# TensorE's factorisation iterations as a loop on the engine

## The diff under test

TensorE's first correlations and sums stay as they were. The 24 iterations that follow are a loop that TensorE itself counts; ScalarE and VectorE are still written out. A wait in the loop can't name a value that grows with i, so each waits for 1 and, in the same instruction, takes the semaphore down by 1. That holds for the `hn`, `nu` and `hp` semaphores, twelve waits in each pass. The waits after the loop are for 1.

```diff
--- before.py
+++ after.py
@@ -1003,15 +1003,19 @@
                                               stop=(n == len(NEAR) - 1), skip_group_check=True)
                 return mm
 
-            def reconstruct(i, j, part):
+            def arrived(name):
+
+                pe.wait_ge(S[name], 1).then_inc(S[name], -1)
+
+            def reconstruct(j, part):
                 tag = ("four", "two")[part] + str(j)
-                pe.wait_ge(S["hn_" + tag], i)
+                arrived("hn_" + tag)
                 reconstruction(j, part).then_inc(S["rec_" + tag], 1)
 
-            def correlate(i, j, part):
+            def correlate(j, part):
 
                 tag = ("four", "two")[part] + str(j)
-                pe.wait_ge(S["nu_" + tag], i + 1)
+                arrived("nu_" + tag)
                 for n, (dy, dx) in enumerate(NEAR):
                     for g in PART_GROUPS[part]:
                         (c, to), (q, h) = FACTOR_PLACE[g], RATIO_PLACE[g]
@@ -1020,9 +1024,9 @@
                                               stop=(n == len(NEAR) - 1), skip_group_check=True)
                 mm.then_inc(S["cv_" + tag], 1)
 
-            def factor_sums(i, j, part):
-
-                pe.wait_ge(S["hp_" + ("four", "two")[part] + str(j)], i + 1)
+            def factor_sums(j, part):
+
+                arrived("hp_" + ("four", "two")[part] + str(j))
                 for c in range(PARTS[part].start, PARTS[part].stop):
                     for quarter in range(4):
                         rows = slice(quarter * PCH, quarter * PCH + PCH)
@@ -1093,23 +1097,26 @@
             put_input(0)
             put_input(1)
             keep_busy(6, 7)
-            for i in range(ITERS):
-                if i:
-                    for part in range(2):
-                        for j in range(IMGS):
-                            reconstruct(i, j, part)
+            def correlations():
                 for part in range(2):
                     for j in range(IMGS):
-                        correlate(i, j, part)
+                        correlate(j, part)
                 for j in range(IMGS):
-                    factor_sums(i, j, 0)
-                    factor_sums(i, j, 1)
+                    factor_sums(j, 0)
+                    factor_sums(j, 1)
+
+            correlations()
+            with pe.Fori(0, ITERS - 1):
+                for part in range(2):
+                    for j in range(IMGS):
+                        reconstruct(j, part)
+                correlations()
 
 
             pe.wait_ge(S["k_fold"], 1)
             for h in range(IMGS):
-                pe.wait_ge(S[f"hn_four{h}"], ITERS)
-                pe.wait_ge(S[f"hn_two{h}"], ITERS)
+                pe.wait_ge(S[f"hn_four{h}"], 1)
+                pe.wait_ge(S[f"hn_two{h}"], 1)
                 for s, (row, col) in enumerate(PIXELS):
                     for c in range(PAIRS):
                         mm = nc.tensor.matmul(parity(bank[BACK[h]][c * PCH:c * PCH + PCH, 0:PIX].unsqueeze(1), 0, row, col), back(s),
```

## What the kernel has to compute

```python
x = x / jnp.maximum(x.sum(axis=1, keepdims=True), EPS)
h = jnp.full((x.shape[0], cout, x.shape[2], x.shape[3]), 1.0 / cout, x.dtype)

def step(h, _):
    recon = conv2d(h, wt, HEADS)          # 3x3, grouped
    nu = x / jnp.maximum(recon, EPS)
    h = h * conv2d(nu, wp, HEADS)         # 3x3, grouped
    h = h / jnp.maximum(h.sum(axis=1, keepdims=True), EPS)
    return (h, None)
h, _ = lax.scan(step, h, None, length=ITERS)
```

## Where the time went without the edit

| | |
|---|---|
| time, median of 3 (lowest, highest) | 240.82 us (239.93, 242.89) |
| profiled execution, its own time / span of its slowest core | 243.74 / 242.0 us |
| TensorE matmul / weight load / VectorE / ScalarE busy | 203.9 / 168.0 / 144.2 / 99.6 us |
| TensorE matmuls, weight loads | 6534, 6534 |
| instruction queue q8 | 51 packets, 0.84 MB |
| mean granted TensorE clock, slowest core | 0.972 |
| first L484 of three iterations in a row starts at | 149.95, 157.10, 163.87 us |

### One profiled run, no edit

One profiled execution on the slowest core, in us unless ns is written; L12 is line 12 of the kernel. 1 busy time (PEld: TensorE's weight loads), 2 busy tenths in 40 slices (PEclk: granted clock), 3 DMA queues, 4 the chain that ended last, 5 costly groups with the idle time before them and its releaser, 6 DMA issues.

```text
span 242.0 us, 14232 instructions; the slowest of 8 cores (235.4 to 242.0 us)
## 1 busy us (share of the span) xinstructions
PE 203.9 (84%) x6534; PEld 168.0 (69%) x6534; DVE 144.2 (60%) x606; ACT 99.6 (41%) x359; POOL 11.3 (5%) x23
## 2 busy tenths in 40 slices
PE   6899999997896888788887788898787798888885
PEld 4446589776685777677776676777676677677654
DVE  1859775446665665666665567566565666666521
ACT  3276571431434443343444334344442343444172
POOL 4341400000000000000000000000000000000000
PEclk9659999999999999999999999999999999999979
DMA  5900000000000000000000000000000000000001
GB/s 104 300 35 3 4 0 4 0 3 3 5 5 4 5 3 5 3 5 7 5 4 5 3 5 5 4 5 3 5 5 3 7 7 3 5 5 3 7 0 33
DMA packets 1532, 3.76 MB, mean 16 GB/s; under 512 B 288, under 2 KB 800, under 8 KB 1472
## 3 DMA queue, kind: packets, MB, share of 16 engines
q1 hardware_dynamic: 1472, 2.85, 4.5%
HBM read 2.65 MB, written 0.20 MB: 12 GB/s over the span
## 4 chain that ended last, share of the span: by engine, by line
PE 58%; DVE 21%; ACT 11%; issue 6%; DMA 2%; DVEq 0%; SPq 0%
PE image L1019 21%; PE image L1002 10%; PE sums L1030 6%; DVE nf L793 5%; DVE rt L781 5%; DVE ru L786 4%; DVE hf L812 3%; ACT ry L480 3%; PE sums L857 3%; ACT ry L478 3%; ACT sums L486 2%; ACT sums L484 2%; PE image L1051 2%; DMA wqkv<-in_wqkv 2%; PE image L895 2%
## 5 line engine op out<-in xcount | busy, mean ns | idle before, releaser
L1019 PE MATMUL image<-nf,band 64*64 64x64 f32 x2400 | 67.4, 224 | 12.6 <-DVE nf L793 10.2
L1019 PEld LDWEIGHTS image<-nf,band 64*64 64x64 f32 x2400 | 56.2, 134 | 23.0 <-DVE nf L793 15.4
L1002 PE MATMUL image<-hf,band 64*64 64x64 f32 x2352 | 55.6, 221 | 15.9 <-DVE hf L812 12.2
L1002 PEld LDWEIGHTS image<-hf,band 64*64 64x64 f32 x2352 | 50.3, 134 | 21.6 <-DVE hf L812 16.0
L484 ACT ACTIVATE sums<-sums 128x64 f32<-128x64 f32 x50 | 10.3, 207 | 81.3 <-PE sums L1030 81.2
L781 DVE SCALAR_TENSOR_TENSOR rt<-image,ry 128x162 f32<-128x162 f32 (+1 forms) x96 | 26.9, 280 | 24.6 <-ACT ry L480 24.6
L478 ACT ACTIVATE ry<-image 128x162 f32<-128x162 f32 (+1 forms) x96 | 25.2, 262 | 21.9 <-PE image L1002 21.8
L793 DVE SCALAR_TENSOR_TENSOR nf<-rt,ru 128x162 f32<-128x162 f32 (+1 forms) x96 | 27.5, 287 | 11.1 <-DVE ru L786 1.4
L812 DVE SCALAR_TENSOR_TENSOR hf<-sums,hf 128x128 f32<-128x128 f32 x100 | 19.7, 253 | 21.0 <-ACT sums L486 20.9
L480 ACT ACTIVATE ry<-ry 128x162 f32<-128x162 f32 (+1 forms) x96 | 29.3, 305 | 3.0
L786 DVE SCALAR_TENSOR_TENSOR ru<-ry,nx 128x162 f32<-128x162 f32 (+1 forms) x96 | 26.5, 276 | 0.0
(11 more groups left out here) (181 smaller groups left out, 161.0 us busy)
## 6 DMA issues: line engine op xcount, KB each, us to landing
band<-in_band SPq DMA_DIRECT2D x1, 768.0 KB, 8.4
con<-in_con SPq DMA_DIRECT2D x1, 456.0 KB, 6.3
w<-in_w SPq DMA_DIRECT2D x1, 336.0 KB, 7.6
w<-in_w SPq DMA_DIRECT2D x1, 288.0 KB, 7.2
xw<-in_xw SPq DMA_DIRECT2D x1, 192.0 KB, 2.6
x<-in_x SPq DMA_DIRECT2D x1, 192.0 KB, 6.4
out<-out_t SPq DMA_DIRECT2D x2, 96.0 KB, 1.7
vec<-in_vec SPq DMA_DIRECT2D x1, 160.5 KB, 2.6
```

The costliest lines, as they stand in the source:

```text
L1002: mm = nc.tensor.matmul(outer(out, dy, dx), band[rows, 1, c, n], square(hf[rows, j, c]), start=(n == 0), stop=(n == len(NEAR) - 1), skip_g ...
L1019: mm = nc.tensor.matmul(square(out), band[rows, 0, q, n], outer(nf[rows, j, q], dy, dx), start=(n == 0), stop=(n == len(NEAR) - 1), skip_g ...
```

## Measured

New time over old: 1.0133, so slower.

| | before | after |
|---|---|---|
| time, median of 10 runs each | 242.3 us | 244.78 us |
| ratio, 95% interval | | 1.0133 (1.0093 to 1.0174) |
| profiled execution, span of its slowest core | 242.0 us | 243.9 us |
| TensorE matmul / VectorE / ScalarE busy | 203.9 / 144.2 / 99.6 us | 200.0 / 143.5 / 97.7 us |
| instruction queue q8 | 51 packets, 0.84 MB | 8 packets, 0.13 MB |

The ratio leaves out executions in a slower state of the chip, so it isn't quite the quotient of the two medians (1.010). By either, the change stays within 2%.

The account below looks back on a forecast made before the run. The prediction took one chain through TensorE, ScalarE and VectorE to bound the iterations, with TensorE its longest member. It summed 240.8 - 5 + 3.6 + 3.6 = 243 us, range 232 to 262.

Parts of the forecast that it names:

- the fetch gaps: In the 25 iterations, times when TensorE waits only for its own instructions, read as late instruction fetches; 5.1 us in total.
- all three terms of the sum: Applied to 240.8 us: 5 us gained from gaps, 3.6 us lost to separate waits, 3.6 us to empty-queue starts.
- Gain: about 5 us: TensorE in the iterations: a looped body should need few fetches, removing gaps of 2.6 + 1.3 + 1.2 = 5.1 us.
- The table agrees: Support for the gaps: the iteration from 157.10 to 163.87, without a gap, took 6.77 us; the one before took 7.15.
- 0.05 us extra: Separate wait 0.09 us against 0.04 carried, at three chain handoffs (first factor, ratio, sums): 0.15 us an iteration, 3.6 over 24.
- I allow 0.15 us an iteration: Behind a separate wait TensorE's first products start from an empty queue: 0.15 us an iteration, 3.6 us in all.
- The add and the branch are hidden: The loop's add and branch fall into the 0.3 to 0.5 us in which TensorE waits for the normalised factor anyway.
- The heavy risk: At the loop's end, a taken branch fetches its target anew: 0.81 us, 24 times, adds 19 us, time near 262.
- The strong way to the other side: Separate waits cost TensorE nothing because it fetches and queues early enough, and all gaps go: 236 us or below.

## Looking back

### Why the prediction was right in its outcome, and which terms were off

**The main cause.** The kernel got 1.3% slower because the change made each of TensorE's waits in the iterations an instruction of its own, where before the first weight load behind it had carried the wait. With the loop kept and the waits carried again (the semaphore taken down by the second product instead) the kernel took 240.48 us, 0.9923 of before, where the change took 1.0133 of it. Written out with the same carried waits and decrements, the kernel took 0.9999 of before, so the loop itself was a gain of 0.8%.

**Predicted 243 us, from 232 to 262; measured 244.78.** The opposing effects were the right ones: the fetch gaps go, separate waits come in their place, and the two nearly balance. But all three terms of the sum were mis-sized, and one was missing. That the total came near is in part luck: against the mean of the cores the gain was put too high by 2.3 us (5 for 2.7) and the losses by 1.5 us (7.2 for 5.7), and the two errors cancel for the most part, +2.2 us forecast against +3.0 on the mean core and +2.5 between the medians. The range was wide, and of the three outcomes the prediction had put the highest chance, 0.40, on slower by over 2%; what came, within 2%, had 0.33.

- *"Gain: about 5 us", from the gaps without a releaser.* Right in kind: code packets fell from 51 to 8, and one gap of 0.8 and one of 0.5 us were left. Too large: the gaps were read from the slowest core, and they differ by core. On the mean of eight, the iterations took 166.65 us before against 163.9 gapless: 2.7 us. Part of a gap also falls where TensorE would have waited anyway: on that slowest core the gaps from the first iteration to the last add up to 5.9 us, and its iterations took 168.0 us, only 4.1 over gapless.
- *"The table agrees": an iteration of 7.15 us with a gap, one of 6.77 without.* Misread. TensorE had no "issue" gap in the one of 7.15; VectorE paused 0.38 us ahead of its last step of the ratio, once, and after the change three iterations still have that pause (7.32 against 6.95 us).
- *"0.05 us extra", on three handoffs, 3.6 us.* The extra is 0.09 us, and on two handoffs: the factor to the reconstruction (0.35 to 0.44 us, start to start) and the ratio to the correlation (0.38 to 0.48). The 0.05 came from taking the 0.04 us of a carried wait between two engines off a separate wait's 0.09 us within VectorE; on TensorE the separate wait adds its whole 0.09. And the wait ahead of the sums is off the chain, since the sums' factor is ready before TensorE has worked off the correlations: in the written-out kernel with separate waits ahead of the sums alone, an iteration without a gap still took 6.77 us. 24 x 2 x 0.09 = 4.3 us: the two errors nearly cancel.
- *"I allow 0.15 us an iteration" for a start from an empty queue, 3.6 us.* This failed in the steady state. From the reconstruction's first product to ScalarE's start it was 0.76 us before and 0.75 after. What is real in the idea showed once: on entering the loop its code has to be fetched, the separate waits kept TensorE from reading ahead to it, and the first iteration took 8.53 us instead of 6.95 on the slowest core, 1.4 us more than the others on the mean of eight. With carried waits in the same loop that extra was 0.2 us. That term was missing, and stands where the allowance stood.
- *The add and the branch are hidden.* Right: they take 0.036 and 0.208 us, while TensorE still works off the sums or waits for the normalised factor, and with carried waits an iteration without a gap took 6.80 us both in the loop and written out.
- *The heavy risk, that each taken branch fetches its target anew, for 262 us.* It did not come: queue q8 moved 8 packets in the whole run. The Trainium skill, "Runtime: NRT & Kernel Launch", section "Instruction fetch mechanics", warns that a taken branch to a target outside the current 2-page window forces a fetch, and gives TensorE 128 KiB. About 31 KB of body (an estimate: 480 instructions, by 0.84 MB for some 13,000) is below the 128 KiB, and this trace agrees in that no gap without a releaser came after the first pass.
- *The strong way to the other side, separate waits that cost nothing, 236 us or below.* It failed: they cost 4.3 us, and even with carried waits the loop came to 240.48 us, since only 2.7 us of gaps were there to win.

The two halves of the change can't be added up. Separate waits without the loop took 286.56 us, 44.9 over the kernel before, measured beside it; the loop took nearly all of that back. With carried waits, by contrast, the written-out form took 243.19 us, no different from before (0.9999). Part of those 44.9 us is a granted clock that fell behind the long gaps. Judged by the change alone, the loop seems to lose; it was what kept the separate waits from costing ten times as much.

### What to carry to other kernels

Look at what a wait becomes: on TensorE a wait carried by the next weight load and a wait that stands alone are different things, 0.09 us apart at each handoff on the chain. If a loop needs its semaphores taken down, put the decrement on a product that carries no wait, and leave the first product behind a wait free of updates. Code that is fetched all the time needs carried waits most, since a separate wait delays the next fetch even where no chain runs through it; a loop on the engine frees it of nearly all of that, and makes the cores even (165.2 to 169.2 us for the iterations before, 169.5 to 169.8 after).

### What was not expected of the hardware

- From the start of a code transfer to the first product behind the gap it takes 2.2 to 2.9 us (2.43 at the longest gap before, 2.5 at one with separate waits written out), while the transfer itself lands within 1.6 us. How much of it shows depends on how early the transfer starts: on the slowest cores the gaps add up to 5.9 us with carried waits, and to 43.7 with twelve separate ones an iteration.
- The idle time of such a gap can cost again by the clock. Behind one of 1.91 us the granted clock was 0.54 for 3.4 us, and 96 products took 3.51 us in place of 2.89. The granted clock fell on single cores in the perceptron at the end too, for whatever reason: at 0.60 and 0.54 over 8 us there, the time behind the iterations was 16.7 us, at the full clock 13.6.
- Four separate waits an iteration ahead of the sums, off the chain, cost 5.6 us in written-out code (248.75 against 243.19 us), though an iteration without a gap was not longer.
- A product that updates a semaphore didn't carry its wait: with the decrement on the first product the wait stayed a separate instruction of 51 ns, and the kernel took 244.12 us; on the second product the wait was carried, and it took 240.48.
- A product of the sums that takes a semaphore down delays them a little. From their first product to their first reader it was 0.635 us with such a product, in the loop and written out, and 0.61 where the wait took the semaphore down or nothing did. In the loop with every wait separate, moving this one decrement from the wait to the first product made an iteration 6.97 us instead of 6.95; in the written-out kernel with carried waits, 6.80 stood against 6.77. The same decrement on a product of the reconstruction or the correlation costs nothing that shows: with it there alone the iteration took 6.77 us.
